# Residual sum on VectorE, routing in 32-column tiles, 2-byte counting and the first dense products among the routing, in a kernel of two transformer layers

## Chip, cores and metric

The kernel runs on one core of a Trainium2 chip. The metric is the device time of one execution in microseconds (us). TensorE multiplies matrices and leaves its results in PSUM, VectorE works on rows of tiles, ScalarE evaluates functions such as Exp and Gelu from tables that have to be loaded, GpSimd does elementwise work and issues indirect DMAs, and SyncE issues the plain ones.

## What is computed

The input is 32 x 64 = 2048 tokens of width 128, in float32. Six stages follow one another, each added to its input: cross attention, linear attention with a small MLP, a mixture of four attention experts, a second cross attention, an attention with relative positions, and a last block. Only the last block matters here:

```
hidden = x + attention(layernorm(x)) @ proj          # causal over the 32 batch rows
xn     = layernorm(hidden)                           # with weight and bias
probs  = softmax(xn @ router)                        # 8 experts
top_p, top_i = top_k(probs, 2);  top_p = top_p / sum(top_p)
# each expert takes its first 640 tokens, in token order
y[e]   = gelu(xn[tokens of e] @ w1[e]) @ w2[e]       # 128 -> 512 -> 128
result = hidden + sum over the token's experts of top_p * y
return x + result
```

The last line is the residual over the whole block: the output is the sum of the block's input X, of H (`hidden`) and of the experts' results.

## The kernel before, in words

The 2048 tokens are 16 tiles of 128. Each stage is a block with one instruction stream per engine; streams meet only through semaphores, each stream runs in its written order, and a block begins when all engines have left the one before. The order of work is written out by hand.

`stage_causal` is the attention of the last block. At its end VectorE takes four groups of four tiles in turn: `finish(g)` adds the projection to the rows and makes H (semaphore `H`), `group_stats` takes mean and variance, GpSimd turns the variance into a factor (L2609, L2611), and `group_norm` (helper line L229) writes the normed rows, one group behind. TensorE then turns a group of rows (`nturn(g)`, L2718), ScalarE copies them with weight and bias into `XnT` (L2789), and TensorE multiplies them with the router (`route(g)`, L2724): one product of 128 tokens by 8 experts for each tile, 4-byte numbers. Written order on TensorE: `nturn(0)`, `nturn(1)`, `route(0)`, `nturn(2)`, `route(1)`, `nturn(3)`, `route(2)`, `route(3)`. VectorE copies the 128 columns of logits out of PSUM at L2845, the last work of the block. GpSimd, behind its four factors, adds H to X, group by group (L2614).

`stage_moe` holds the experts. Experts 0 and 1 are "dense": all tokens go through them in place, eight units u of 512 tokens (e = u // 4, g = u % 4). `dense_up(u)` is four products of 512 columns into the four banks `up_bank(f)` (L3057), ScalarE applies Gelu into `dT` (L3041), `dense_down(u)` sums 16 products (L3066), and VectorE's `weigh_dense(u)` adds the result times its gate to X (L2978). Experts 2 to 7 are "sparse": their rows are scattered to a buffer in device memory by 32 indirect DMAs of GpSimd (L3025), loaded expert by expert (SyncE, L2898), turned (`turn(i)`, L3091), scaled by VectorE (L2990), multiplied up (L3109) and down (L3120), weighed (L3005) and scattered back (L3030); the sums come back at the end (L2917, L2921) and are added to X (L3012, L3018).

Where a token goes is worked out at the start of the block: VectorE ranks the logits, marks the chosen experts in `sel` (L2944) and normalises the gates (L2953 to L2956); TensorE counts, for each token, how many before it chose the same expert (`positions`, L3073 and L3076: one product with the strict triangle `tri`, 15 with `ones`); from the counts VectorE makes the slots (L2959 to L2968, semaphore `placed`), and GpSimd's scatters start. TensorE's written order is `dense_up(0)`, `positions`, `dense_up(1)` to `dense_up(3)`, then for each unit u `dense_down(u)`, `dense_up(u + 4)`; `turn(0)` stands ahead of `dense_down(7)`, and the sparse experts follow. The weights of the dense experts are loaded during the attention (semaphore `dense`).

A 4-byte product shows as two records of TensorE in the trace.

Of the kernel before, what the change touches and what calls it, by code (L numbers as in the profile page):

```python
# [24 lines left out]
P = 128  # L25
# [97 lines left out]
def bc(ap, shape):  # L123
    return ap.broadcast_to(shape)
# [2399 lines left out]
def moe_ahead(K):  # L2524

    nc, es = K.nc, K.es
    K.late = K.sems(es, "moe_", "dense const")
# [5 lines left out]
    M.offs, M.spare = sb("offs", [P, TOPK, TILES, E1]), sb("spare", [P, TOPK, TILES])  # L2533
    M.logits, M.rows, M.affine = sb("logits", [P, TILES, E1]), sb("rows", [P, TILES, ROW7]), sb("affine", [D, 2])
    K.moe = M


def stage_causal(K):
# [5 lines left out]
    with ExitStack() as st:  # L2544
# [11 lines left out]
        SCALE = 1.0 / float(HD) ** 0.5  # L2556
        QT, KT = sb("QT", [D, TILES * P]), sb("KT", [D, TILES * P])
        Vbd = sb("Vbd", [P, TILES, NB, G, 4, HD + 1])
        RK = sb("RK", [P, 2, T2, NB, 8, S5])
        Pr, PT, mx = sb("P", [P, 2, UCOL]), sb("PT", [P, 2, UCOL]), sb("mx", [P, 2, 32])  # L2560
# [6 lines left out]
        with nc.Block() as block:  # L2567
# [9 lines left out]
            def _(pool):  # L2577
# [17 lines left out]
                pool.memset(A7.less[:, :, :, :].rearrange("p t a b -> p t (a b)")[:, :, bass.ds(0, E1, E1 + 1)], 0.0)  # L2595
                pool.tensor_scalar(A7.sparse[:, :], w("expert"), float(DENSE), None, ALU.is_ge)
                for k in range(TOPK):
                    pool.tensor_scalar(A7.spare[:, k, :], w("token"), float(SLOTS + k * N), None, ALU.add).then_inc(
                        late["const"], 1)
# [6 lines left out]
                for g in range(GROUPS):  # L2606
# [4 lines left out]
                    pool.tensor_tensor(rs7[:, cols], rs7[:, cols], K.nhalf[:, cols], ALU.pow).then_inc(n7["rstd"], 1)  # L2611
                for g in range(GROUPS):
                    tiles = slice(g * GT, (g + 1) * GT)
                    pool.tensor_tensor(K.X[:, tiles, :], K.X[:, tiles, :], K.H[:, tiles, :], ALU.add)  # L2614

            @block.tensor
            def _(pe):
# [103 lines left out]
                def route(g):  # L2721
                    pe.wait_ge(n7["copied"], g + 1)
                    for t in range(g * GT, (g + 1) * GT):
                        last = pe.matmul(K.psO[:, t * E1:(t + 1) * E1], K.XnT[:, t * P:(t + 1) * P], w("rw5"), start=True,  # L2724
                                         stop=True)
                    return last

                pe.transpose(K.psM[:, 0:P], row("ln2w"), K.ident)
                pe.transpose(K.psM[:, P:2 * P], row("ln2b"), K.ident).then_inc(n7["cols"], 1)
                nturn(0)  # L2730
                for g in range(1, GROUPS):
                    nturn(g)
                    route(g - 1)
                route(GROUPS - 1).then_inc(n7["logits"], 1)

            @block.scalar
            def _(act):
# [49 lines left out]
                for g in range(GROUPS):  # L2787
                    act.wait_ge(n7["turned"], g + 1)
                    act.activation(K.XnT[:, g * GT * P:(g + 1) * GT * P], psV[g % 2], ACT.Identity, bias=affine[:, 1:2],  # L2789
                                   scale=affine[:, 0:1]).then_inc(n7["copied"], 1)  # L2790

            @block.vector
# [55 lines left out]
def stage_moe(K):  # L2848
# [8 lines left out]
    with ExitStack() as st:  # L2857
        s = K.sems(st, "e7_", "chain shifted exped counted summed placed scattered dh dgelu dy dyout xin0 xin1 w1in0 "
                              "w1in1 w2in0 w2in1 turned xT h gelu y yout back0 back1 back2 back3 loaded0 loaded1 loaded2 loaded3 last0 last1 last2 last3 added stored")
        sb = lambda n, sh, dt=F32: st.enter_context(nc.sbuf_tensor("e7_" + n, sh, dt))  # L2860
        mx, ex, rank = sb("mx", [P, TILES]), sb("ex", [P, TILES, E1]), sb("rank", [P, TILES, E1])
        sel, pick = sb("sel", [P, TILES, E1]), sb("pick", [P, TOPK, TILES, E1])
        slot, picked = sb("slot", [P, TOPK, TILES, E1]), sb("picked", [P, TOPK, TILES])
        into, gate = sb("into", [P, TOPK, TILES], U32), sb("gate", [P, TILES, DENSE])
        dT = sb("dT", [P, 4, FC, 512])
        xin, xT = sb("xin", [P, 2, R, ROW7]), sb("xT", [D, 2, CAP])
# [4 lines left out]
        psH = [K.psS[1], K.psT]  # L2871
        up_bank = lambda f: K.psS[f // 2][:, (f % 2) * 512:(f % 2 + 1) * 512]
        down_bank = lambda u: K.psT[:, (u % 2) * 512:(u % 2 + 1) * 512]
# [5 lines left out]
        with nc.Block() as block:  # L2879
# [50 lines left out]
            def _(dve):  # L2930
# [39 lines left out]
                def weigh_dense(u):  # L2970
                    e, g = divmod(u, 4)
                    dve.wait_ge(s["dy"], u + 1)
                    if e == 0:
                        dve.wait_ge(s["placed"], 1)
                    wait(dve, s["dyout"], u - 3)
                    for i in range(4):
                        t = 4 * g + i
                        last = dve.scalar_tensor_tensor(K.X[:, t, :], down_bank(u)[:, i * D:(i + 1) * D],  # L2978
                                                        gate[:, t, e:e + 1], K.X[:, t, :], ALU.mult, ALU.add)
                    last.then_inc(s["dyout"], 1)  # L2980
# [16 lines left out]
                for i in range(NS):  # L2997
# [9 lines left out]
                dve.wait_ge(s["dyout"], UNITS)  # L3007
                for g in range(4):
# [24 lines left out]
            @block.scalar  # L3033
            def _(act):
                act.wait_ge(s["shifted"], 1)
                act.activation(ex[:, :, :], ex[:, :, :], ACT.Exp).then_inc(s["exped"], 1)
                for u in range(UNITS):
                    wait(act, s["dy"], u - 3)
                    for f in range(FC):
                        act.wait_ge(s["dh"], FC * u + f + 1)  # L3040
                        act.activation(dT[:, u % 4, f, :], up_bank(f), ACT.Gelu).then_inc(s["dgelu"], 1)  # L3041
                for i in range(NS):
                    par = i % 2
                    wait(act, s["y"], R * (i - 1))
                    for f in range(FC):
                        act.wait_ge(s["h"], FC * i + f + 1)
                        act.activation(hT[:, par, f, :], psH[f % 2][:, 0:CAP], ACT.Gelu).then_inc(s["gelu"], 1)  # L3047

            @block.tensor
            def _(pe):  # L3050
                def dense_up(u):
                    if u >= UNITS:
                        return
                    e, g = divmod(u, 4)
                    for f in range(FC):
                        wait(pe, s["dgelu"], FC * (u - 1) + f + 1)
                        pe.matmul(up_bank(f), M.w1[:, e, f * P:(f + 1) * P], K.XnT[:, g * 512:(g + 1) * 512], start=True,  # L3057
                                  stop=True).then_inc(s["dh"], 1)

                def dense_down(u):  # L3060
                    e, g = divmod(u, 4)
                    pe.wait_ge(s["dgelu"], FC * (u + 1))
                    wait(pe, s["dyout"], u - 1)
                    for i in range(4):
                        for f in range(FC):
                            last = pe.matmul(down_bank(u)[:, i * D:(i + 1) * D], dT[:, u % 4, f, i * P:(i + 1) * P],  # L3066
                                             M.w2[:, e, f, :], start=(f == 0), stop=(f == FC - 1))
                    last.then_inc(s["dy"], 1)

                def positions():  # L3070

                    pe.wait_ge(s["counted"], 1)
                    last = pe.matmul(pos, w("tri"), sel[:, :, :], start=True, stop=False, skip_group_check=True)  # L3073
                    for t in range(TILES - 1):
                        n = TILES - 1 - t
                        last = pe.matmul(pos[:, t + 1:, :], w("ones"), bc(sel[:, t:t + 1, :], [P, n, E1]), start=False,  # L3076
                                         stop=(n == 1), skip_group_check=True)
                    last.then_inc(s["summed"], 1)

                pe.wait_ge(K.late["dense"], 32)  # L3080
                dense_up(0)
                positions()
                for u in range(1, 4):
                    dense_up(u)
# [9 lines left out]
                for u in range(UNITS):  # L3094
                    if u == UNITS - 1:
                        pe.wait_ge(s["dgelu"], FC * UNITS)
                        turn(0)
                    dense_down(u)
                    dense_up(u + 4)
# [90 lines left out]
```

## Time and profile before

| | us |
|---|---|
| median of 3 runs | 1049.34 |
| lowest and highest run | 1047.14, 1051.15 |
| the profiled execution: its own time | 1048.41 |
| the profiled execution: span from first to last instruction | 1046.6 |
| mean granted clock of TensorE in it | 0.954 |
| busy in the span: TensorE | 951.4 (91%) |
| busy in the span: VectorE, ScalarE, GpSimd | 645.6, 518.7, 458.5 |

All times of the trace are counted from the span's start. The granted clock is a share of 2.4 GHz: 1.00 is 2.4, 0.50 is 1.2 GHz, and a value between is a mean over a stretch that saw both. In a timeline a row is: start, duration, engine, line, operation, output and inputs, shapes, count, and in brackets the idle time of the engine ahead of it and what ended it. Rows of neighbouring instructions of one line are merged into one.

### The profile page before, as it was taken

To read this page: it belongs to the slowest core of one execution; us is meant where nothing else is said; L and a number is where in the kernel's file an instruction comes from. 1 tells how busy PE (TensorE), PEld (TensorE's weight loads), DVE (VectorE), ACT (ScalarE), POOL (GpSimd) and SP (SyncE) were. 2 spreads that over 40 slices of the span, in tenths; PEclk is the share of its full clock that TensorE was granted. 3 is DMA by queue.
4 is the path that set the end of the run, shared out by engine and by line. 5 is a ranking of instruction groups with operands and counts; after the bars stand their busy time and mean duration, and the time that the engine had idled before them with its cause. 6 is when DMAs were issued, how large, how long until landed. Compare 5 with 4: busy or idle time off the path is not lost. (4 is left out here: it accounts for less than half of the span.)

```text
span 1046.6 us, 26820 instructions
## 1 busy us (share of the span) xinstructions
PE 951.4 (91%) x10835; PEld 723.0 (69%) x10835; DVE 645.6 (62%) x1312; ACT 518.7 (50%) x1071; POOL 458.5 (44%) x505
## 2 busy tenths in 40 slices
PE   6999999999778878999999999989899788799993
PEld 5788888888556667888887666664365456668772
DVE  4555665556536648667788788855699576712334
ACT  3655555555335336666666566645455447242221
POOL 2322332433222536667768343413244375365343
PEclk9999999999899879999999999989999799699997
DMA  9300070000000010000000000006942100112326
GB/s 297 133 1 1 2 203 2 2 1 2 1 1 1 1 41 2 3 2 2 3 2 3 1 2 3 2 3 215 388 124 82 34 11 3 41 45 73 94 95 184
DMA packets 46490, 55.05 MB, mean 53 GB/s; under 512 B 4416, under 2 KB 38720, under 8 KB 45856
## 3 DMA queue, kind: packets, MB, share of 16 engines
q1 hardware_dynamic: 44384, 49.07, 14.9%
q0 software_dynamic: 1984, 4.26, 1.2%
q8 instruction: 88, 1.44, 0.6%
q14 instruction: 34, 0.28, 0.1%
HBM read 30.13 MB, written 23.19 MB: 51 GB/s over the span
## 5 line engine op out<-in xcount | busy, mean ns | idle before, releaser
L595 POOL TENSOR_TENSOR c_P<-c_P,c_rl 128x1024 f32<-128x1024 f32 x32 | 60.7, 1896 | 130.5 <-DVE c_rl L816 130.5
L1831 ACT COPY e_PT<-probsT 128x512 f32<-128x512 f32 x128 | 68.9, 591 | 82.7 <-PE probsT L1664 82.6
L683 PEld LDWEIGHTS mixed<-c_xs,c_AQ 128*128 128x128 f32 x512 | 66.0, 197 | 34.3 <-issue 34.2
L813 DVE TENSOR_REDUCE c_rl<-c_P 128x8 f32<-128x1024 f32 x32 | 39.0, 1220 | 78.1 <-ACT c_P L364 78.1
L1840 ACT ACTIVATE e_P<-e_P 128x512 f32<-128x512 f32 x128 | 74.6, 640 | 0.9 <-DVE e_P L1945 0.5
L711 PE MATMUL mixed<-c_PT,c_cs 128*128 128x512 f32 x128 | 69.0, 621 | 4.9 <-ACT c_RT L777 3.1
L683 PE MATMUL mixed<-c_xs,c_AQ 128*128 128x128 f32 x512 | 71.2, 285 | 1.9 <-POOL c_xs L581 1.1
L777 ACT COPY c_RT<-mixed 128x512 f32<-128x512 f32 x64 | 37.5, 586 | 63.0 <-PE mixed L711 63.0
L1664 PE MATMUL probsT<-W,e_P 128*128 128x128 f32 x512 | 68.2, 277 | 0.0
L697 PE MATMUL scores<-ctxT,c_GT 128*128 128x128 f32 x512 | 63.6, 277 | 2.0 <-ACT XnT L479 1.2
L721 PEld LDWEIGHTS mixed<-c_VO,c_RT 128*128 128x128 f32 x512 | 60.1, 196 | 5.3 <-ACT c_RT L777 5.3
L721 PE MATMUL mixed<-c_VO,c_RT 128*128 128x128 f32 x512 | 61.8, 280 | 2.0 <-ACT c_RT L777 2.0
L1942 DVE TENSOR_REDUCE e_mx<-scores 128x16 f32<-128x1024 f32 x32 | 39.1, 1223 | 39.0 <-PE scores L1650 38.9
L697 PEld LDWEIGHTS scores<-ctxT,c_GT 128*128 128x128 f32 x512 | 59.6, 192 | 4.8 <-issue 4.7
L1664 PEld LDWEIGHTS probsT<-W,e_P 128*128 128x128 f32 x512 | 57.8, 142 | 0.6
L768 ACT COPY c_GT<-mixed 128x256 f32<-128x256 f32 x128 | 41.3, 376 | 28.5 <-PE mixed L683 28.5
L386 ACT COPY c_PT<-probsT 128x512 f32<-128x512 f32 x64 | 34.3, 593 | 38.7 <-PE probsT L376 38.7
L1755 PEld LDWEIGHTS mixed<-e_V,e_PT 128*64 128x64 f32 x1024 | 33.2, 140 | 26.4 <-ACT e_PT L1831 25.6
L353 DVE TENSOR_REDUCE c_mx<-scores 128x8 f32<-128x1024 f32 x32 | 38.5, 1203 | 18.8 <-PE scores L697 18.8
L1984 DVE TENSOR_REDUCE e_mx<-scores 128x8 f32<-128x1024 f32 x32 | 39.0, 1218 | 15.4 <-PE scores L1735 14.9
L3030 POOL DMA_INDIRECT hbm_results<-e_yo,e_ids x30 | 28.8, 960 | 44.1 <-DVE e_yo L3005 38.6
L2188 POOL TENSOR_TENSOR u_RK<-u_KT,W 128x1024 f32<-128x1024 f32 x16 | 30.4, 1902 | 39.0 <-PE scores L2265 36.2
(403 smaller groups left out, 2340.2 us busy)
## 6 DMA issues: line engine op xcount, KB each, us to landing
hbm_dist<-u_Z SPq DMA_DIRECT2D x16, 768.0 KB, 7.6
u_S<-hbm_dist SPq DMA_DIRECT2D x64, 128.0 KB, 2.7
hbm_results<-c_blank SPq DMA_DIRECT2D x1, 3072.0 KB, 15.3
e_w<-in_w SPq DMA_DIRECT2D x12, 256.0 KB, 2.7
e_dT<-hbm_results SPq DMA_DIRECT2D x12, 256.0 KB, 4.5
W<-in_wpack SPq DMA_DIRECT2D x1, 2489.0 KB, 13.9
hbm_slots<-c_blank SPq DMA_DIRECT2D x6, 350.0 KB, 6.6
e_xin<-hbm_slots SPq DMA_DIRECT2D x6, 350.0 KB, 3.7
```

What stands on the lines that cost most here:

```text
L595: pool.tensor_tensor(pr, pr, bc(rl[:, a.up, :].unsqueeze(2), [P, PAIRS, KEYS]), ALU.mult).then_inc(s["scaled"], 1)
L683: last = pe.matmul(bank[:, (h % 4) * P:(h % 4 + 1) * P], AQ[:, h, :], xs[:, a.par, :], start=True, stop=True)
L697: last = pe.matmul(K.psS[a.up][:, c * KEYS:(c + 1) * KEYS], GT[:, a.par, a.u, 2 * c:2 * c + 2, :].rearrange("p h q -> p (h q)"), K.ctxT[:, ...
L711: pe.matmul(K.psO[:, :], cs[:, a.up, :], at.PT[:, a.up, r * 512:(r + 1) * 512], start=True, stop=True).then_inc(s["read"], 1)
L721: last = pe.matmul(K.psO[:, 0:D], RT[:, a.par, h, :], VO[:, h, :], start=(h == 0), stop=(h == HEADS - 1))
L768: last = act.copy(GT[:, a.par, b, 4 * r:4 * r + 4, :], bank[:, :].rearrange("p (h b q) -> p h b q", h=4, b=TB)[:, :, b, :])
L813: dve.tensor_reduce(rl[:, a.up, :], at.P[:, a.up, :].rearrange("p (g k) -> p g k", g=PAIRS), AX.X, ALU.add).then_inc(s["chain"], 1)
L1664: last = pe.transpose(K.psT[:, i * P:(i + 1) * P], Pr[:, n % 2, i * P:(i + 1) * P], K.ident)
L1831: act.copy(PT[:, n % 2, half * 512:(half + 1) * 512], K.psT[:, half * 512:(half + 1) * 512]).then_inc(s["tcopied"], 1)
L1840: act.activation(Pr[:, n % 2, cols], Pr[:, n % 2, cols], ACT.Exp, scale=0.5 if n < TOTAL else CSCALE).then_inc(s["exped"], 1)
L1942: dve.tensor_reduce(top, sc, AX.X, ALU.max).then_inc(s["maxed"], 1)
L1984: dve.tensor_reduce(top, sc, AX.X, ALU.max).then_inc(s["maxed"], 1)
```

## The change

Six edits that belong together. GpSimd's addition of H to X leaves the attention block. VectorE does it instead in the experts' block, four tiles after each of the first four sparse experts; the results of dense expert 0 are now added to H, those of expert 1 to X. The router's product of a tile is split into four products of 32 tokens, each in its own 32 columns of the array. `sel`, `tri` and `ones` are 2-byte numbers (bfloat16) in the counting; the last two are cast by GpSimd during the attention. The four products of `dense_up(0)` move to the attention block, two after `route(0)` and two after `route(1)`, with their Gelu on ScalarE behind the copies of groups 1 and 2; TensorE's order in the experts' block is then `dense_up(1)`, `positions`, `dense_up(2)`, `dense_up(3)` and as before. For that, `dT` shares its memory with `QT`, `KT` and `RK` of the attention, which are dead by then.

```
 def moe_ahead(K):
+    M.shared = sb("shared", [P, 4 * (FFN // P) * 512])
+    M.dT = M.shared[:, :].rearrange("p (u f n) -> p u f n", u=4, f=FFN // P)
+    M.trib, M.onesb = mb("trib"), mb("onesb")
...
 # stage_causal, GpSimd
+                pool.tensor_copy(A7.trib[:, :], w("tri"))
+                pool.tensor_copy(A7.onesb[:, :], w("ones"))
...
-                for g in range(GROUPS):
-                    tiles = slice(g * GT, (g + 1) * GT)
-                    pool.tensor_tensor(K.X[:, tiles, :], K.X[:, tiles, :], K.H[:, tiles, :], ALU.add)
 # stage_causal, TensorE
                 def route(g):
                     pe.wait_ge(n7["copied"], g + 1)
                     for t in range(g * GT, (g + 1) * GT):
-                        last = pe.matmul(K.psO[:, t * E1:(t + 1) * E1], K.XnT[:, t * P:(t + 1) * P], w("rw5"), start=True,
-                                         stop=True)
+                        for c in range(4):
+                            lo = t * P + 32 * c
+                            last = pe.matmul(K.psO[32 * c:32 * c + 32, t * E1:(t + 1) * E1], K.XnT[:, lo:lo + 32], w("rw5"),
+                                             start=True, stop=True)
                     return last
+                def dense_up(f):
+                    if f == 0:
+                        pe.wait_ge(K.late["dense"], 32)
+                    pe.wait_ge(s["H"], f + 1)
+                    pe.matmul(A7.up_bank(f), A7.w1[:, 0, f * P:(f + 1) * P], K.XnT[:, 0:512], start=True,
+                              stop=True).then_inc(K.late["dh"], 1)
...
                     nturn(g)
                     route(g - 1)
+                    if g < GROUPS - 1:
+                        dense_up(2 * g - 2)
+                        dense_up(2 * g - 1)
 # stage_causal, ScalarE, behind the copy of group g
+                    if g in (1, 2):
+                        for f in (2 * g - 2, 2 * g - 1):
+                            act.wait_ge(K.late["dh"], f + 1)
+                            act.activation(A7.dT[:, 0, f, :], A7.up_bank(f), ACT.Gelu).then_inc(K.late["dgelu"], 1)
 # stage_moe
-        sel, pick = sb("sel", [P, TILES, E1]), sb("pick", [P, TOPK, TILES, E1])
+        sel = st.enter_context(nc.sbuf_tensor("e7_sel", [P, TILES, E1], BF16))
 # VectorE
+                    rows_of = K.X if e else K.H
...
+                    if i < 4:
+                        tiles = slice(4 * i, 4 * i + 4)
+                        dve.wait_ge(s["dyout"], UNITS)
+                        dve.tensor_tensor(K.X[:, tiles, :], K.X[:, tiles, :], K.H[:, tiles, :], ALU.add).then_inc(s["hsum"], 1)
 # ScalarE
-                for u in range(UNITS):
+                for u in range(1, UNITS):
 # TensorE
-                    last = pe.matmul(pos, w("tri"), sel[:, :, :], start=True, stop=False, skip_group_check=True)
+                    last = pe.matmul(pos, M.trib[:, :], sel[:, :, :], start=True, stop=False, skip_group_check=True)
...
-                pe.wait_ge(K.late["dense"], 32)
-                dense_up(0)
+                dense_up(1)
                 positions()
-                for u in range(1, 4):
+                for u in range(2, 4):
                     dense_up(u)
```

## Rows read from the trace of the kernel before

**Rows 1.** The page: granted clock of TensorE in 40 equal slices, in tenths.

```profile
PEclk9999999999899879999999999989999799699997
```

**Rows 2.** The chain that ended last, from 909 us: start, duration, what.

```profile
909.36 5.29 PE scores L3057 x8
...
914.87 3.25 PE mixed L3076 x30
918.12 10.40 PE scores L3057 x24
```

**Rows 3.** The timeline of all engines, end of the attention block.

```profile
890.28 0.23 POOL L2609 TENSOR_SCALAR n_rstd<-n_mv 128x4 f32<-128x4 f32 x1 [13.16 <-DVE n_mv L221]
...
896.06 1.11 PE L2718 MATMUL probsT<-W,r_rows 128*128 128x128 f32 x4 [2.26 <-DVE r_rows L229]
...
897.84 1.08 DVE L229 TENSOR_SCALAR r_rows<-H,n_mv,n_rstd 128x128 f32<-128x128 f32 x4
...
899.34 4.93 POOL L2614 TENSOR_TENSOR X<-X,H 128x512 f32<-128x512 f32 x4
899.40 4.95 DVE L229 TENSOR_SCALAR r_rows<-H,n_mv,n_rstd 128x128 f32<-128x128 f32 x4 [0.47 <-POOL n_rstd L2611]
...
904.40 1.11 PE L2718 MATMUL probsT<-W,r_rows 128*128 128x128 f32 x4 [2.80 <-DVE r_rows L229]
...
905.31 3.42 PE L2724 MATMUL mixed<-W,XnT 128*128 128x8 f32 x16
905.55 0.78 ACT L2789 ACTIVATE XnT<-probsT,r_affine 128x512 f32<-128x512 f32 x1 [4.64 <-PE probsT L2718]
908.76 0.29 DVE L2845 COPY r_logits<-mixed 128x128 f32<-128x128 f32 x1 [4.42 <-PE mixed L2724]
```

**Rows 4.** The same timeline, opening of the experts, up to the first sparse rows.

```profile
910.33 1.28 ACT L3041 ACT_TABLE_LOAD   x1
...
911.63 0.60 ACT L3041 ACTIVATE e_dT<-scores 128x512 f32<-128x512 f32 x1
...
913.27 0.23 DVE L2944 TENSOR_SCALAR e_sel<-e_rank 128x128 f32<-128x128 f32 x1
...
914.97 0.29 DVE L2956 TENSOR_TENSOR e_ex<-e_ex,e_mx 128x128 f32<-128x128 f32 x1
...
918.23 0.42 DVE L2959 TENSOR_TENSOR e_slot<-mixed,r_offs 128x256 f32<-128x256 f32 x1 [2.97 <-PE mixed L3076]
...
921.03 1.24 POOL L3025 DMA_INDIRECT hbm_slots<-r_rows,e_into  x1 [16.77 <-DVE e_into L2968]
...
960.44 0.96 POOL L3025 DMA_INDIRECT hbm_slots<-r_rows,e_into  x1 [0.30 <-issue]
962.73 7.08 SPq L2898 DMA_DIRECT2D e_xin<-hbm_slots  x3
...
966.99 0.58 PEld L3091 LDWEIGHTS scores<-W,e_xin 128*128 128x128 f32 x5
```

**Rows 5.** The tile of the sparse rows, 955 to 972 us: its three loads.

```profile
DMA to landing us min/median/max: 3.1/3.2/4.0
```

**Rows 6.** Windows: length, busy time and count of each engine, granted clock, DMA share, GB/s.

```profile
886.00:892.50 6.50, 6.43 (x31) 6.43 (x32) 4.18 (x21) 0.01 (x1) 1.50 (x4) 0.53 0.00 1
...
893.90:896.00 2.10, 0.00 (x0) 0.00 (x0) 2.06 (x13) 0.78 (x1) 0.82 (x2) 0.89 0.04 8
...
912.00:913.00 1.00, 1.00 (x3) 0.53 (x2) 0.99 (x1) 0.26 (x2) 0.00 (x0) 0.69 0.91 322
```

**Rows 7.** The timeline of TensorE, value products of the attention, in 32-column tiles.

```profile
837.16 1.43 PE L2630 MATMUL probsT<-W,XnT 128*32 128x32 f32 x128
```

**Rows 8.** One line's instructions, 2-byte products: count, duration in ns, min/median/max.

```profile
L2640 PE MATMUL scores<-u_tri,u_rep x16: 376/379/390, 849.0 to 874.4; 128*128 128x512 bf16 x16
```

**Rows 9.** The timeline of all engines, among the sparse experts and behind them.

```profile
986.54 0.17 DVE L2987 CAST e_ids<-e_xin 128x5 uint32<-128x5 f32 x1 [4.52 <-PE scores L3091]
...
1031.35 2.86 DVE L3012 TENSOR_TENSOR X<-X,e_dT 128x512 f32<-128x512 f32 x4
```

More of the change, by code:

```diff
@@ L2526, in moe_ahead @@
     nc, es = K.nc, K.es
-    K.late = K.sems(es, "moe_", "dense const")
+    K.late = K.sems(es, "moe_", "dense const dh dgelu")
     sb = lambda n, sh: es.enter_context(nc.sbuf_tensor("r7_" + n, sh, F32))
@@ L2533, in moe_ahead @@
     M.offs, M.spare = sb("offs", [P, TOPK, TILES, E1]), sb("spare", [P, TOPK, TILES])
+    M.shared = sb("shared", [P, 4 * (FFN // P) * 512])
+    M.dT = M.shared[:, :].rearrange("p (u f n) -> p u f n", u=4, f=FFN // P)
+    mb = lambda n: es.enter_context(nc.sbuf_tensor("r7_" + n, [P, P], BF16))
+    M.trib, M.onesb = mb("trib"), mb("onesb")
+    M.up_bank = lambda f: K.psS[f // 2][:, (f % 2) * 512:(f % 2 + 1) * 512]
     M.logits, M.rows, M.affine = sb("logits", [P, TILES, E1]), sb("rows", [P, TILES, ROW7]), sb("affine", [D, 2])
@@ L2556, in stage_causal @@
         SCALE = 1.0 / float(HD) ** 0.5
-        QT, KT = sb("QT", [D, TILES * P]), sb("KT", [D, TILES * P])
+        QT, KT = A7.shared[:, 0:TILES * P], A7.shared[:, TILES * P:2 * TILES * P]
         Vbd = sb("Vbd", [P, TILES, NB, G, 4, HD + 1])
-        RK = sb("RK", [P, 2, T2, NB, 8, S5])
+        RK = A7.shared[:, 2 * TILES * P:].rearrange("p (n x b h k) -> p n x b h k", n=2, x=T2, b=NB, h=8)
         Pr, PT, mx = sb("P", [P, 2, UCOL]), sb("PT", [P, 2, UCOL]), sb("mx", [P, 2, 32])
@@ L2857, in stage_moe @@
     with ExitStack() as st:
-        s = K.sems(st, "e7_", "chain shifted exped counted summed placed scattered dh dgelu dy dyout xin0 xin1 w1in0 "
+        s = K.sems(st, "e7_", "chain shifted exped counted summed placed scattered dy dyout hsum xin0 xin1 w1in0 "
                               "w1in1 w2in0 w2in1 turned xT h gelu y yout back0 back1 back2 back3 loaded0 loaded1 loaded2 loaded3 last0 last1 last2 last3 added stored")
@@ L2861, in stage_moe @@
         mx, ex, rank = sb("mx", [P, TILES]), sb("ex", [P, TILES, E1]), sb("rank", [P, TILES, E1])
-        sel, pick = sb("sel", [P, TILES, E1]), sb("pick", [P, TOPK, TILES, E1])
+        sel = st.enter_context(nc.sbuf_tensor("e7_sel", [P, TILES, E1], BF16))
+        pick = sb("pick", [P, TOPK, TILES, E1])
         slot, picked = sb("slot", [P, TOPK, TILES, E1]), sb("picked", [P, TOPK, TILES])
         into, gate = sb("into", [P, TOPK, TILES], U32), sb("gate", [P, TILES, DENSE])
-        dT = sb("dT", [P, 4, FC, 512])
+        dT, up_bank = M.dT, M.up_bank
         xin, xT = sb("xin", [P, 2, R, ROW7]), sb("xT", [D, 2, CAP])
@@ L2871, in stage_moe @@
         psH = [K.psS[1], K.psT]
-        up_bank = lambda f: K.psS[f // 2][:, (f % 2) * 512:(f % 2 + 1) * 512]
         down_bank = lambda u: K.psT[:, (u % 2) * 512:(u % 2 + 1) * 512]
@@ L2975, in weigh_dense @@
                     wait(dve, s["dyout"], u - 3)
+                    rows_of = K.X if e else K.H
                     for i in range(4):
                         t = 4 * g + i
-                        last = dve.scalar_tensor_tensor(K.X[:, t, :], down_bank(u)[:, i * D:(i + 1) * D],
-                                                        gate[:, t, e:e + 1], K.X[:, t, :], ALU.mult, ALU.add)
+                        last = dve.scalar_tensor_tensor(rows_of[:, t, :], down_bank(u)[:, i * D:(i + 1) * D],
+                                                        gate[:, t, e:e + 1], rows_of[:, t, :], ALU.mult, ALU.add)
                     last.then_inc(s["dyout"], 1)
@@ L3006, in _ @@
                             s["yout"], 1)
-                dve.wait_ge(s["dyout"], UNITS)
+                    if i < 4:
+                        tiles = slice(4 * i, 4 * i + 4)
+                        dve.wait_ge(s["dyout"], UNITS)
+                        dve.tensor_tensor(K.X[:, tiles, :], K.X[:, tiles, :], K.H[:, tiles, :], ALU.add).then_inc(s["hsum"], 1)
+                dve.wait_ge(s["hsum"], 4)
                 for g in range(4):
@@ L3036, in _ @@
                 act.activation(ex[:, :, :], ex[:, :, :], ACT.Exp).then_inc(s["exped"], 1)
-                for u in range(UNITS):
+                for u in range(1, UNITS):
                     wait(act, s["dy"], u - 3)
                     for f in range(FC):
-                        act.wait_ge(s["dh"], FC * u + f + 1)
-                        act.activation(dT[:, u % 4, f, :], up_bank(f), ACT.Gelu).then_inc(s["dgelu"], 1)
+                        act.wait_ge(K.late["dh"], FC * u + f + 1)
+                        act.activation(dT[:, u % 4, f, :], up_bank(f), ACT.Gelu).then_inc(K.late["dgelu"], 1)
                 for i in range(NS):
@@ L3055, in dense_up @@
                     for f in range(FC):
-                        wait(pe, s["dgelu"], FC * (u - 1) + f + 1)
+                        wait(pe, K.late["dgelu"], FC * (u - 1) + f + 1)
                         pe.matmul(up_bank(f), M.w1[:, e, f * P:(f + 1) * P], K.XnT[:, g * 512:(g + 1) * 512], start=True,
-                                  stop=True).then_inc(s["dh"], 1)
+                                  stop=True).then_inc(K.late["dh"], 1)
                 def dense_down(u):
                     e, g = divmod(u, 4)
-                    pe.wait_ge(s["dgelu"], FC * (u + 1))
+                    pe.wait_ge(K.late["dgelu"], FC * (u + 1))
                     wait(pe, s["dyout"], u - 1)
@@ L3072, in positions @@
                     pe.wait_ge(s["counted"], 1)
-                    last = pe.matmul(pos, w("tri"), sel[:, :, :], start=True, stop=False, skip_group_check=True)
+                    last = pe.matmul(pos, M.trib[:, :], sel[:, :, :], start=True, stop=False, skip_group_check=True)
                     for t in range(TILES - 1):
                         n = TILES - 1 - t
-                        last = pe.matmul(pos[:, t + 1:, :], w("ones"), bc(sel[:, t:t + 1, :], [P, n, E1]), start=False,
+                        last = pe.matmul(pos[:, t + 1:, :], M.onesb[:, :], bc(sel[:, t:t + 1, :], [P, n, E1]), start=False,
                                          stop=(n == 1), skip_group_check=True)
                     last.then_inc(s["summed"], 1)
-                pe.wait_ge(K.late["dense"], 32)
-                dense_up(0)
+                dense_up(1)
                 positions()
-                for u in range(1, 4):
+                for u in range(2, 4):
                     dense_up(u)
@@ L3095, in _ @@
                     if u == UNITS - 1:
-                        pe.wait_ge(s["dgelu"], FC * UNITS)
+                        pe.wait_ge(K.late["dgelu"], FC * UNITS)
                         turn(0)
```

## The prediction

> **What bounds the kernel now.** I read the chain that ended last first, in order of time. From 909.36 us to the end it lies on TensorE almost without a gap: the up products of the first dense unit (5.29 us), the 30 records of the counting sums (3.25), three more units of up products (10.40) and on through the dense and the sparse experts [rows 2]. The slices of the page show TensorE's clock at full speed but for a few stretches, one of them just ahead of this chain [rows 1]. So I read the timeline on both sides of 909.36, the end of the attention block and the opening of the experts [rows 3, 4], and the windows of the clock there [rows 6]. Three things stand out.
>
> First, the end of the attention block is slowed by a collision. VectorE scales four tiles of rows in 1.08 us, but the last four take 4.95 us, exactly while GpSimd adds the residual (4.93 us) [rows 3]. TensorE waits 2.80 us for them, then turns, and the 16 records of the last two groups of routing take 3.42 us.
>
> Second, a queue runs beside the chain and nearly touches it. GpSimd issues 32 scatters from 921.03 to 960.44; at 962.73 SyncE issues the load of the first sparse expert's rows, and TensorE reaches the transposes of these rows at 966.99 [rows 4]. Of the three loads in that stretch one took 3.2 us to land, one 3.1 and one 4.0 [rows 5]. The first of a queue should be the quicker of the two issued together: 962.73 + 3.2 = 965.9. So TensorE came 1.05 us after the rows (between 0.25 and 1.15 by 4.0 and 3.1). Whatever makes TensorE faster by more than that turns into a wait, unless the scatters start earlier too.
>
> Third, the granted clock. In 886.0 to 892.5 it is 0.53 on average, so it is at 1.2 GHz until about 892.1 and at 2.4 after; TensorE had then worked since 886.07, 6.0 us. In 893.9 to 896.0 TensorE does nothing and the mean is 0.89: it fell at about 895.5, some 1.6 us into the idleness. It rose again at about 912.6, after 3.3 us of unbroken work since 909.36 [rows 2, 6]. The whole routing ran at 1.2 GHz.
>
> **The change, part by part.** The end of the attention block, up to the start of the experts' block. The transposes of group 1 start at 896.06 as before. The routing of group 0 follows 0.91 us later (as 905.31 follows 904.40) [rows 3]. It is now 16 products in column tiles, 32 records. The nearest row is the value products, 128 records of 32-column tiles in 1.43 us, 11 ns each, mostly at 2.4 GHz [rows 7]; at 1.2 I take twice that, 0.7 us, against 1.71 (half of 3.42). So dense up 0 and 1 start at 897.7. A record of theirs takes 0.433 us at 2.4 GHz (10.40 / 24) [rows 2], 0.867 at 1.2; four records end at 901.1. The transposes of group 2 wait for nothing any more and end near 902.0, the routing of group 1 near 902.5. With the residual gone, VectorE's last rows are ready at 899.40 + 1.08 = 900.5 instead of 904.35. Dense up 2 and 3 take 1.73 us at 2.4 GHz, to 904.3, the last transposes 0.7, ScalarE's copy 0.78 with 0.1 of signals, the last routing 0.35 and 0.25 to drain: 906.5. The copy of the logits (0.29) and the step to the next block (909.05 to 909.36) make 907.15 against 909.36: 2.2 us earlier. This takes the clock to rise at about 902, after the longer of the two stretches seen. If it rises at 899.4, after the shorter, the same sum gives 3.6; if it stays at 1.2 GHz through the routing, it gives -0.3 (dense up 2 and 3 cost 3.47, and each later step twice). I take 2.2.
>
> The tiles are the part for which a rule speaks against the change. The Trainium skill (TensorEngine Tiling, Instruction Overhead) gives every matmul an overhead of some 60 cycles and advises against splitting a dimension that is small already; by that, as an estimate, 32 records at 25 ns would take 0.8 us where the row gives 0.35, and the sum would be 0.45 us less for the last group. What a routing that is no shorter would do is the fourth rival.
>
> ScalarE's share: the Gelu of dense up (0.60 each) and a table load (1.28) [rows 4] fit in its idle 4.64 us ahead of the last copy [rows 3]; the last Gelu ends about when the last transposes do, so I charge nothing, 0.6 us if it is late. At the opening of the experts the Exp needs its table back, 1.28 us, and Gelu again 1.28. The exponentials ended 0.97 us after the block's start (the load behind them begins at 910.33) and will end at 2.25; VectorE's selection, which goes ahead of their use, ends at 4.14. The first Gelu of dense up 1 is then free at about 3.6 and is waited for at about 6. Without that cover each costs 1.28. GpSimd's two casts lie in its idle 13.16 us ahead of the variances [rows 3].
>
> The opening of the experts, from the block's start to the slots. Before, the slots were computed at 918.23, 8.87 after the start: behind dense up 0 (5.29, cold clock) and the counting (3.25) [rows 2, 4]. Now dense up 1 takes 3.44 at 2.4 GHz, and the selection is ready at 913.50 - 909.36 = 4.14. The counting is 16 products in 2-byte numbers. Such products have one record each (two in each of eight units, 16 records) [rows 8], where 4-byte ones have two (30 for 15). At most 16 x 0.108 = 1.73 us, so 5.9 to 6.0 with a signal; VectorE's gates end at 915.26, 5.90 after the start, so faster counting would bring no more. The slots move by 8.87 - 6.0 = 2.85 us. If the clock starts low, dense up 1 takes 5.29 and the gain is 1.85.
>
> The scatters thus start 2.2 + 2.85 = 5.05 us earlier, and their pace of 1.26 us (39.41 / 31) is GpSimd's own. TensorE gains more: 2.2, 2.8 on the counting, and one unit of 3.47 fewer in this block: 8.47. The rows of the first sparse expert come 5.05 earlier, and with the 1.05 that TensorE was late before, their transposes start 6.1 us earlier, after a wait of 8.47 - 6.1 = 2.4 us. Queued behind this wait on TensorE are the last dense down products and all sparse experts, up to the end of the kernel; they keep their length.
>
> The wait has a price. The clock fell after 1.6 us of idleness [rows 6], so I expect it to fall here, and to stay low for 3.3 to 6.0 us of work; half of that is lost, 1.65 to 3.0. I take 1.65. If it does not fall, nothing is lost.
>
> The residual on VectorE: four adds of about 0.72 us (2.86 / 4), one after each of the first four sparse experts, where VectorE idles 4.52 us for TensorE [rows 9]. Cost nothing; 2.9 us in all without that cover. The dense sums go to H rather than X at the same size: nothing.
>
> Sum: 2.2 + 2.85 + 1.05 - 1.65 = 4.45 us. The bounds together are -0.3 + 1.85 + 0.25 - 3.0 = -1.2 and 3.6 + 2.85 + 1.15 = 7.6.
>
> **The rivals.** (1) The clock survives the wait. The wait is only 0.8 us longer than the idleness after which it fell: gain 6.1. (2) The rows are never late, and TensorE's own path sets the time: gain 8.47. Against it speaks the slack of about 1 us. (3) The clock stays at 1.2 GHz through the routing, as it did before; there transposes and 8-column products stood between the gaps, and now dense products fill them. Gain 4.45 - 2.5 = 1.95. (4) The tiled routing is no shorter than the old: groups 0 and 1 delay the dense products by about 1 us each, part of it regained by an earlier rise, and the last group costs 0.5 more. Gain about 4.45 - 1.6 = 2.85. (5) Slower than before: after the wait the clock stays low through the first sparse experts. It decides from 12.2 us at 1.2 GHz on (half of it is the 6.1). Before, it once stayed low for 17 us, from 895.5 to 912.6, while TensorE's work had gaps; that would cost 8.5 and make the kernel 2.4 us slower. Against it: the clock stays full in the slices of the sparse experts, with the small gaps that they have [rows 1].
>
> **How the numbers follow.** The profiled execution took 1048.41 us, the median of the runs is 1049.34, 0.93 above it. The forecast is 1048.41 - 4.45 = 1043.96 by the profile, 1044.9 from the median, and I give the latter. In the same way: (1) 1043.2, (2) 1040.9, (3) 1047.4, (4) 1046.5, (5) 1051.7. Chances: forecast 0.44, (1) 0.20, (2) 0.04, (3) 0.14, (4) 0.08, (5) 0.06, anything else 0.04. About 0.5% (5.25 us) is what a measurement of this kernel can tell from no change. Below 1044.1 lie three tenths of the forecast, four fifths of (1) and all of (2): faster 0.33. Slower by as much needs 23 us of low clock: 0.05 with the unnamed. The same: 0.62. The range takes in (1), (3), (4) and nearly (2): 1041.0 to 1048.8.
>
> **What would show it.** VectorE's last rows at about 1.1 us; the block's start at 907; the first scatter 5 us earlier; an idle TensorE of 2 to 3 us ahead of the transposes of the first sparse rows, with their load as releaser; a granted clock of half speed right behind it. The prediction is wrong if TensorE does not wait there, if the dense products in the routing run at 1.2 GHz to the end, or if VectorE's adds delay a sparse expert.

## The result, and the profile after

The changed kernel took 1040.39 us in the median of its first four runs, against 1048.90 for the kernel before beside them: a ratio of 0.9927 [0.9902, 0.9952]. Two later measurements, on two different chips, gave 0.9943 [0.9922, 0.9965] and 0.9927 [0.9898, 0.9957] (medians 1043.23 and 1042.48). The mean of the three, 0.9932, is 7.1 us of 1048.9. The forecast was 4.45.

The profiled execution (1042.96 us, span 1041.1) was the slowest of its four, and VectorE's first sum into H came at 890.70, 2.5 us later than before, with the same work ahead of it but for GpSimd's two casts and the shared memory. So all stretches below are counted from that sum.

The timeline of the changed kernel at the end of the attention block answers to [rows 3]:

```profile
890.70 0.69 DVE L2850 TENSOR_TENSOR H<-scores,H 128x512 f32<-128x512 f32 x1 [3.33 <-PE scores L2698]
...
898.57 0.66 PE L2722 MATMUL probsT<-W,r_rows 128*128 128x128 f32 x4 [2.26 <-DVE r_rows L229]
...
899.16 0.62 PE L2730 MATMUL mixed<-W,XnT 128*32 128x8 f32 x32
...
899.71 3.40 PE L2738 MATMUL scores<-XnT,r_w 128*128 128x512 f32 x4
...
901.91 1.12 DVE L229 TENSOR_SCALAR r_rows<-H,n_mv,n_rstd 128x128 f32<-128x128 f32 x4 [0.47 <-POOL n_rstd L2618]
...
903.84 1.99 PE L2738 MATMUL scores<-XnT,r_w 128*128 128x512 f32 x4
...
905.66 0.60 PE L2722 MATMUL probsT<-W,r_rows 128*128 128x128 f32 x4
...
907.18 0.44 PE L2730 MATMUL mixed<-W,XnT 128*32 128x8 f32 x32 [0.55 <-ACT XnT L2805]
907.70 0.29 DVE L2865 COPY r_logits<-mixed 128x128 f32<-128x128 f32 x1 [4.67 <-PE mixed L2730]
```

The collision is gone: VectorE's last rows take 1.12 us, not 4.95. They are ready at 903.03, and TensorE, busy with dense products until then and beyond, turns them at 905.66 without a wait. The first two dense products run at 1.2 GHz (3.40 us for four records), the next two at 2.4 (1.99). A routing of a group takes 0.62 or 0.44 us.

The opening of the experts answers to [rows 4]:

```profile
908.25 1.28 ACT L3061 ACT_TABLE_LOAD   x1 [1.13 <-PEq L2572]
...
908.29 3.67 PE L3082 MATMUL scores<-XnT,r_w 128*128 128x512 f32 x8 [0.67 <-PEq L2572]
...
909.55 0.31 ACT L3061 ACTIVATE e_ex<-e_ex 128x128 f32<-128x128 f32 x1
...
912.20 0.23 DVE L2964 TENSOR_SCALAR e_sel<-e_rank 128x128 bf16<-128x128 f32 x1
...
912.55 0.65 PE L3101 MATMUL mixed<-e_sel,r_onesb 128*128 128x120 bf16 x15
...
913.90 0.29 DVE L2976 TENSOR_TENSOR e_ex<-e_ex,e_mx 128x128 f32<-128x128 f32 x1
...
914.23 0.42 DVE L2979 TENSOR_TENSOR e_slot<-mixed,r_offs 128x256 f32<-128x256 f32 x1
...
917.03 1.24 POOL L3050 DMA_INDIRECT hbm_slots<-r_rows,e_into  x1 [15.16 <-DVE e_into L2988]
```

The slots follow right behind VectorE's gates, without a wait for the counting. And the chain that ended last, which lay on TensorE before, now runs through the scatters and the load of the first sparse rows:

```profile
955.20 0.96 POOL hbm_slots L3050
956.46 2.28 DMA hbm_slots<-r_rows,e_into
958.76 3.33 DMA e_xin<-hbm_slots
962.23 0.74 PE scores L3115 x5
962.97 3.59 PE probsT L3091 x32
```

Windows of the changed kernel around the wait (length, busy and count of TensorE first, granted clock third from the end):

```profile
899.50:902.50 3.00, 3.00 (x26) 1.43 (x21) 2.49 (x14) 2.42 (x3) 1.26 (x2) 0.50 0.00 0
...
958.90:962.20 3.30, 0.01 (x1) 0.00 (x0) 1.13 (x4) 0.00 (x0) 0.00 (x0) 1.00 0.71 197
962.20:966.40 4.20, 4.17 (x38) 4.20 (x39) 1.09 (x3) 0.00 (x0) 0.00 (x0) 1.00 0.33 79
```

TensorE waits 3.3 us, and in this execution its clock does not fall. VectorE's adds stand in idle time, as forecast: behind the first one VectorE still idles 3.92 us for TensorE (the timeline among the sparse experts):

```profile
977.10 0.68 DVE L3031 TENSOR_TENSOR X<-X,H 128x512 f32<-128x512 f32 x1
981.71 0.17 DVE L3008 CAST e_ids<-e_xin 128x5 uint32<-128x5 f32 x1 [3.92 <-PE scores L3115]
```

### The profile page after: what moved, and what is told of

It is laid out like the page before. It is cut to its first block and busy times, and to the rows that moved or that the text cites. A ratio compares the mean times of both kernels' runs of the same rounds, so it can differ in the third digit from the quotient of the medians.

```text
span 1041.1 us, 26985 instructions
## 1 busy us (share of the span) xinstructions
PE 944.2 (91%) x10915; PEld 713.0 (68%) x10915; DVE 644.9 (62%) x1316; ACT 520.7 (50%) x1073; POOL 454.1 (44%) x503
```

## The experiments

Each stretch below is read from one trace of each kernel: from the first sum into H to the start of the experts' block (VectorE's first instruction), from there to the slots, from there to the first weight load of the first sparse rows' transposes, and the sum of these three. The next column goes on from there to the first up product of the sparse experts (4.2 us at 2.4 GHz with a dense unit in between; 2.4 to 2.5 where that unit stands ahead of the transposes, in the last three rows). Ratios are to the kernel before, measured beside it; kernels measured on different chips are compared by them.

| kernel | H to block | to slots | to transposes | sum | then to products | ratio [interval] |
|---|---|---|---|---|---|---|
| before | 21.18 | 8.87 | 48.76 | 78.81 | 4.23 | 1 |
| before, second trace | 21.18 | 10.17 | 48.76 | 80.11 | 4.23 | one execution |
| changed | 17.59 | 5.94 | 47.97 | 71.50 | 4.18 | 0.9927 [0.9902, 0.9952] |
| changed, second | 18.99 | 5.93 | 48.01 | 72.93 | 5.56 | 0.9943 [0.9922, 0.9965] |
| changed, third | 17.56 | 5.94 | 48.09 | 71.59 | 4.19 | 0.9927 [0.9898, 0.9957] |
| dense products back | 15.65 | 6.49 | 48.77 | 70.91 | 4.23 | 0.9933 [0.9907, 0.9960] |
| half of the scatters | 17.52 | 5.94 | 44.41 | 67.87 | 4.23 | 0.9890 [0.9867, 0.9914] |
| residual alone | 18.21 | 9.99 | 48.77 | 76.97 | 4.22 | 0.9973 [0.9951, 0.9995] |
| residual back | 18.89 | 5.94 | 48.02 | 72.85 | 7.07 | 0.9952 [0.9937, 0.9967] |
| tiles back | 17.25 | 6.02 | 48.00 | 71.27 | 5.80 | 0.9954 [0.9936, 0.9972] |
| 4-byte counting back | 17.71 | 8.03 | 47.84 | 73.58 | 5.81 | 0.9960 [0.9942, 0.9978] |
| wait filled | 16.21 | 5.94 | 47.98 | 70.13 | 2.49 | 0.9898 [0.9875, 0.9922] |
| wait filled, second | 18.34 | 5.93 | 48.08 | 72.35 | 2.40 | 0.9903 [0.9874, 0.9931] |
| wait filled, split | 15.03 | 6.16 | 48.90 | 70.09 | 2.49 | 0.9899 [0.9869, 0.9929] |

**The changed kernel again** (no edit).

> The changed kernel once more, for its time and for a second trace. Theory Q (the queue of 32 scatters now sets the time): TensorE waits 2 to 3.5 us for the first sparse rows in this trace too, and the time is 1040 to 1043 us. The clock at that wait: if it falls in this execution, the 3.3 to 6 us behind it run at 1.2 GHz and this execution is 1.6 to 3 us longer than one in which it does not. Theory T (TensorE's own work sets the time): the wait was chance, none here.

1043.23 us. The wait is there again, 3.36 us, and here the clock falls in it. Windows and timeline of TensorE in this execution:

```profile
958.50:961.00 2.50, 0.07 (x1) 0.00 (x0) 1.13 (x4) 0.00 (x0) 0.00 (x0) 1.00 0.57 144
961.00:962.00 1.00, 0.08 (x1) 0.11 (x2) 0.00 (x0) 0.00 (x0) 0.00 (x0) 0.70 1.10 318
962.00:964.50 2.50, 2.50 (x12) 2.50 (x13) 1.09 (x3) 0.00 (x0) 0.00 (x0) 0.50 0.06 18
```

```profile
961.92 1.30 PE L3115 MATMUL scores<-W,e_xin 128*128 128x128 f32 x5 [3.36 <-DMA e_xin<-hbm_slots]
963.02 4.59 PE L3091 MATMUL probsT<-r_w,r_shared 128*128 128x128 f32 x32
967.45 1.25 PE L3133 MATMUL scores<-e_xT,e_w 128*128 128x512 f32 x4
```

From the transposes to the first sparse products it takes 5.53 us (961.92 to 967.45) against 4.15 in the first trace (962.23 to 966.38): the fall costs 1.4 us, a little under the 1.6 to 3 expected. A wait of the same length lets the clock fall in one execution and not in another. The kernels with the residual, the tiles or the 4-byte counting back wait at the same place, 3.37, 2.42 and 2.26 us, and the clock fell in or just behind the wait in each of their traces: 2.9, 1.6 and 1.6 us more up to the products than 4.18. That makes four falls in six traces.

**Dense products back at the opening.**

```
-                    if g < GROUPS - 1:
-                        dense_up(2 * g - 2)
-                        dense_up(2 * g - 1)
...
-                dense_up(1)
+                dense_up(0)
                 positions()
-                for u in range(2, 4):
+                for u in range(1, 4):
```

> The changed kernel with dense up 0 and its Gelu back at the opening of the experts. Theory Q: TensorE has 3.3 us to spare at the first sparse rows, so a unit of 3.4 us more there costs nothing, while the routing, without the dense products in it, ends about 1.5 us earlier: 1039 to 1041 us against 1040.4, with almost no wait left. Theory T: TensorE has one unit of 3.5 us more on its path: 1043 to 1044. The rival on the clock (the dense products keep the clock up and that is the gain): the routing and the opening run at 1.2 GHz and the time is 1043 or more.

The edit also moves ScalarE's Gelu of that unit and the wait for the weights. 1041.57 us beside 1043.23, with overlapping intervals: the dense products in the routing bring nothing that can be measured. The routing ends 1.9 us earlier without them, the slots come 0.5 later, and TensorE reaches the transposes without a wait, some 0.8 us behind their rows (load issued at 956.86, 3.2 to 3.3 us to land):

```profile
950.41 10.88 PE L3084 MATMUL probsT<-r_w,r_shared 128*128 128x128 f32 x96
961.13 0.71 PE L3109 MATMUL scores<-W,e_xin 128*128 128x128 f32 x5
```

This holds for theory Q. The clock did run low through the routing and the opening there, as the rival said (0.62 us for the tiled routing, 5.84 for the first dense products), but it did not make the kernel slower.

**Half of the scatters.**

```
-                    for k in range(TOPK):
+                    for k in range(1):
                         pool.indirect_dma_start(...)
-                sp.wait_ge(s["scattered"], 16 * TILES * TOPK)
+                sp.wait_ge(s["scattered"], 16 * TILES)
```

> The changed kernel with the 16 scatters of the first choice only; those of the second choice are left out, so half of the sparse experts' work runs on blank rows. Theory Q: the queue ends 20 us earlier, TensorE does not wait at all, and the time falls by the wait of 3.3 us, to about 1037. Theory T: TensorE sets the time, nothing changes: 1040.4.

1036.92 us, 6.3 under the changed kernel beside it. TensorE does not wait, and the transposes come 3.6 us earlier after the slots (44.41 against 48.01). That is the wait; the rest of the 6.3, the price of the fallen clock among it, was not separated. The queue is the bound of the changed kernel.

**The wait filled.**

```
                 for u in range(UNITS):
-                    if u == UNITS - 1:
-                        pe.wait_ge(K.late["dgelu"], FC * UNITS)
-                        turn(0)
                     dense_down(u)
                     dense_up(u + 4)
+                pe.wait_ge(K.late["dgelu"], FC * UNITS)
+                turn(0)
...
-                for u in range(UNITS - 1):
+                for u in range(UNITS):
                     weigh_dense(u)
                 rows_in(0)
-                weigh_dense(UNITS - 1)
```

> The changed kernel with the transposes of the first sparse rows behind the last dense down products, on TensorE and on VectorE. Theory Q: the wait of 3.3 us is filled with 3.6 us of dense products; what follows is the transposes and 1.4 us of VectorE's scaling in the open, so about 1.8 us less, 1038.6. Theory T: no wait to fill, the scaling comes into the open: 1.5 to 2 us more, 1042.

1038.45 us, 4.8 us under the changed kernel beside it, where 1.8 were expected. In the timeline the dense products of the last units are now one run (x128), the transposes follow without a wait, and VectorE's scaling is in the open (1.67 us):

```profile
945.82 14.45 PE L3090 MATMUL probsT<-r_w,r_shared 128*128 128x128 f32 x128
960.11 0.71 PE L3114 MATMUL scores<-W,e_xin 128*128 128x128 f32 x5
962.49 1.35 PE L3131 MATMUL scores<-e_xT,e_w 128*128 128x512 f32 x4 [1.67 <-DVE e_xT L3011]
```

From the start of the block to the sparse products it takes 56.41 us in both traces of this kernel. The changed kernel takes 58.09 and 58.22 where its clock stays up, so the filling itself saves 1.7 to 1.8 as expected, and 59.50 where the clock fell, 3.1 more. The remainder of the 4.8 is not explained. The chain that ended last lies on TensorE again from the counting on and holds no scatter.

**Residual alone.** The kernel before with `pool.tensor_tensor(K.X, K.X, K.H)` of the attention moved to VectorE as in the change, nothing else.

> The kernel before with the residual moved to VectorE and nothing else. Theory C (the collision at the end of the attention cost what it seemed to): the last rows are ready 3.9 us earlier, but the last two groups of routing (3.4 us at 1.2 GHz) stay, so the experts' block starts 2.5 to 3 us earlier and the time falls by as much, to about 1045 against 1047.6. Rival R: the whole gain of the change is this part: 1041. Rival V: VectorE's four adds delay the sparse experts and give 2.9 us back: 1047.6.

0.9973, 2.8 us, as theory C says, though the interval reaches from 0.5 to 5.1. The rows are quick, and the last routing of 3.42 us follows at once:

```profile
896.83 1.11 DVE L229 TENSOR_SCALAR r_rows<-H,n_mv,n_rstd 128x128 f32<-128x128 f32 x4 [0.47 <-POOL n_rstd L2611]
...
899.77 3.42 PE L2721 MATMUL mixed<-W,XnT 128*128 128x8 f32 x16
```

**Residual back on GpSimd**, in the changed kernel.

> The changed kernel with the residual back on GpSimd. Theory C: VectorE's last rows take 4.9 us again and are ready about 3.8 us later, but TensorE was busy with dense products until 2.2 us after them, so the start of the experts moves by 1.6 us only and the time with it: about 1.6 us above the changed kernel. Rival R: the whole gain goes, 1046 or more. Rival V: no adds among the experts, nothing lost: the time of the changed kernel.

0.9952 against 0.9932: 2.1 us, but the intervals overlap. The collision is back in full, yet in this trace it costs the start of the block nothing: the rows are ready at 898.42 + 4.97 = 903.39, and TensorE comes from its dense products to their transposes at 903.45:

```profile
898.36 4.95 POOL L2621 TENSOR_TENSOR X<-X,H 128x512 f32<-128x512 f32 x4
898.42 4.97 DVE L229 TENSOR_SCALAR r_rows<-H,n_mv,n_rstd 128x128 f32<-128x128 f32 x4 [0.47 <-POOL n_rstd L2618]
...
903.45 0.66 PE L2725 MATMUL probsT<-W,r_rows 128*128 128x128 f32 x4
...
960.09 1.30 PE L3113 MATMUL scores<-W,e_xin 128*128 128x128 f32 x5 [3.37 <-DMA e_xin<-hbm_slots]
...
967.12 1.25 PE L3131 MATMUL scores<-e_xT,e_w 128*128 128x512 f32 x4
```

The block starts 18.89 us after H, as in the second trace of the changed kernel (18.99), where the first dense products were as slow (3.78 us in both). In the first trace of the changed kernel TensorE turned the last rows from 14.96 us after H on; with the collision they come 16.19 after it and would, by estimate, have cost 1.2 there. So the collision's price in the changed kernel hangs on the clock, and the 2.1 us are not shown to be its price.

**Tiles back to one product.**

```
-                        for c in range(4):
-                            lo = t * P + 32 * c
-                            last = pe.matmul(K.psO[32 * c:32 * c + 32, ...], K.XnT[:, lo:lo + 32], w("rw5"), ...)
+                        last = pe.matmul(K.psO[:, ...], K.XnT[:, t * P:(t + 1) * P], w("rw5"), ...)
```

> The changed kernel with the router's product of a tile in one piece again. Theory Q with the tiles as the trace shows them (32 records in 0.44 to 0.62 us): groups 0 and 1 take 1 and 0.5 us more, the last one 0.5 more, all ahead of the start of the experts, so 1.5 to 2 us more than the changed kernel. Rival (tiles bring nothing on 8 columns): the same time.

By the time, inconclusive: the ratio, 0.9954, is 2.3 us above the mean of the changed kernel, but the intervals overlap. By the trace, the block starts 0.3 us earlier than in the first trace of the changed kernel, but here the clock was at 2.4 GHz through the whole routing (granted clock 1.00). The trace of the filled wait, whose routing is that of the changed kernel, has the same clock there and starts its block 16.21 us after H, against 17.25. With like clocks, in one trace each, the tiles bring 1.0 us, less than the 1.5 to 2 expected. In the trace of tiles back, group 0 takes 0.96 us, and the last two groups run as one:

```profile
897.95 0.96 PE L2728 MATMUL mixed<-W,XnT 128*128 128x8 f32 x8
...
904.04 2.14 PE L2728 MATMUL mixed<-W,XnT 128*128 128x8 f32 x16
```

In the trace of the filled wait:

```profile
898.34 0.44 PE L2730 MATMUL mixed<-W,XnT 128*32 128x8 f32 x32
```

**4-byte counting back.**

```
-                    last = pe.matmul(pos, M.trib[:, :], sel[:, :, :], ...)
+                    last = pe.matmul(pos, w("tri"), sel[:, :, :], ...)
...
```

`ones` and `sel` go back to 4-byte numbers with it.

> The changed kernel with 4-byte numbers in the counting. Theory Q: the counting takes 3.4 us in place of 0.7 and ends about 7.7 us after the block's start, 1.8 us behind the gates; the scatters start 1.8 us later and the time is 1.8 us above the changed kernel. Theory T (TensorE's own work sets the time): 2.7 us more. Rival: the counting was hidden behind VectorE: the same time.

0.9960, 2.9 us above the mean, with overlapping intervals. In the trace the slots come 2.1 us later, behind a wait for the counting:

```profile
913.37 3.41 PE L3101 MATMUL mixed<-e_sel,W 128*128 128x120 f32 x30
...
916.89 0.42 DVE L2979 TENSOR_TENSOR e_slot<-mixed,r_offs 128x256 f32<-128x256 f32 x1 [2.13 <-PE mixed L3101]
```

**Three kernels on one chip**: the changed one, the one with the filled wait, and the latter with only two dense products left in the routing (`if g == 1` in place of `if g < GROUPS - 1`, and the other two ahead of `dense_up(1)`).

> The changed kernel beside the two below, on the same chip: 1041 to 1043 us, about 0.6% under the kernel before. The trace again has a wait of 2.5 to 3.5 us ahead of the first sparse rows; whether the clock falls in it differs from execution to execution.

> The transposes of the first sparse rows behind the last dense down products, once more: 1.8 us under the changed kernel by the filled wait, and some tenths more where the clock would have fallen in it. If the first result was chance, the same time as the changed kernel.

> As the kernel above, but only two dense products stay among the routing; the other two of that unit open the experts, ahead of dense up 1. Theory Q: the routing ends about 1.5 us earlier, and at the opening TensorE has room for two products before the counting is due (1.7 + 3.5 us against 5.9 less 0.7), so the scatters start 1.5 us earlier and the time falls by 1.5 us more: 3.3 us under the changed kernel. Rival (the opening has no room, since ScalarE loads its tables twice before the first Gelu): the counting comes late and the 1.5 us are lost again: the time of the kernel above.

1042.48, 1039.27 and 1038.30 us. The filled wait is again below the changed kernel, by 3.2 us. The intervals of the ratios overlap here, but in the first measurement each of its six runs (1035.93 to 1039.33) lies below each of the seven of the changed kernel (1041.04 to 1044.26). The split adds nothing that can be measured. Its block starts 1.2 us earlier than that of the filled wait with the same clock (15.03 us after H against 16.21, both at 2.4 GHz through the whole routing), and the opening has the room: six dense products take 5.51 us and the slots still come 6.16 after the start. But the first sparse products come 57.55 us after that start, against 56.41. TensorE is the later one, as with the filled wait already, and the chain holds no scatter:

```profile
954.93 9.39 PE probsT L3090 x84
964.35 1.12 DVE X L2999 x4
965.47 0.08 DVE e_ids L3008
```

So neither the expected 1.5 us nor the rival's late counting: once the wait is filled, TensorE's own path is the bound, and the split gained nothing.

**The kernel before again** (no edit).

> The kernel before once more, for a second trace of it: how far its own stretches vary with the clock. In the first trace 21.2 us lie between VectorE's first sum into H and the start of the experts, 8.9 from there to the slots, 48.8 from the slots to the first sparse rows' transposes. If the first trace was typical, these come again within 0.5 us; if the clock makes them, the first lies between 20 and 22.5 and the second between 7.5 and 10, and the sum of 78.8 within 2 us.

Its one execution took 1046.22 us, beside 1049.26 for another of the same kernel. The first stretch comes again to the hundredth, 21.18. The second is 10.17, not 8.87, just beyond the range expected: the clock stayed low longer, and the same eight records take 6.58 us where the first trace has 5.29 [rows 2].

```profile
906.94 6.58 PE L3057 MATMUL scores<-XnT,r_w 128*128 128x512 f32 x8 [0.63 <-PEq L2567]
...
917.10 0.42 DVE L2959 TENSOR_TENSOR e_slot<-mixed,r_offs 128x256 f32<-128x256 f32 x1 [4.26 <-PE mixed L3076]
```

## Why the prediction was right, and where it was not

The mechanism was the forecast one, with one step taken as certain that is not. The collision went, the scatters started earlier and became the bound, and TensorE waits for the first sparse rows (2.4 us forecast, 3.3 to 3.4 measured). The direction was right; the size was too small, 4.45 us for 7.1, and the case of more than 0.5% had only 0.33. Term by term, from the three traces of the changed kernel and the two of before:

- The start of the block: 2.2 forecast; 3.6, 2.2 and 3.6 measured. The case of 3.6, which I gave for an early rise, came in two traces of three. In the profiled one the clock was still high for the transposes of group 1 and fell only in the middle of the routing behind them.
- The slots: the new stretch was right to a tenth (6.0 forecast, 5.94 measured). The old one was taken from one execution, 8.87, in which the clock had risen 3.3 us into the block; the second trace and the kernel with the residual alone have 10.17 and 9.99. So 2.85 was forecast, and 2.9 to 4.2 are gained.
- The late rows: 1.05 forecast, 0.7 to 0.8 measured (48.76 to 47.97 and 48.09).
- The clock at the wait: -1.65 forecast. It fell in one trace of three and cost 1.4 there; in the other two it stayed up, which was rival (1), with a chance of 0.20. In the three other kernels with this wait it fell each time and cost 1.6 to 2.9. So the size of a fall was costed right; taking it as certain is the step that missed. How often it falls is not settled by six traces.

With the means of the three traces the sum is 3.1 + 3.6 + 0.75 - 0.5 = 6.95, and 7.1 were measured. Most of what was missing in the forecast is thus the clock, in three places: it fell later and rose earlier in the routing than I took it to in two of three traces, the 8.87 of the kernel before was its quick case, and it did not always fall at the wait. With the falls of all six traces (-1.25 on average) the sum would be 6.2; the measured ratio does not tell these two apart.

The time: 1040.39 of the first measurement lies 0.6 us under the range, 1043.23 and 1042.48 inside it.

Two parts were costed right: the adds on VectorE cost nothing, and the two table loads at the opening are hidden (the exponentials end at 909.86, 1.57 us after the start). The Trainium skill (ScalarE: Activation LUTs, What ACT_TABLE_LOAD costs) gives a switch 1283 ns of load and 1380 of drain; the load is the same here, 1.28 us, but the Exp starts 0.02 us behind it and shows no drain; the measurement decides.

Rivals (2), (3) and (4) did not come: TensorE waits, the clock rises during the dense products, and the tiled routing is short. A routing of a group took 0.44 us at 2.4 GHz, 27.5 ns for each of its 16 products or 14 for each of the 32 records. The Trainium skill (TensorEngine Tiling, Instruction Overhead) gives a matmul some 60 cycles, by estimate 25 ns at 2.4 GHz: counted by products the measurement agrees, counted by records, as the forecast did, it does not, and no run here tells which to count. What is split here is the 128 tokens of a tile, not the 8 experts, so the prediction was wrong to hold the Trainium skill's advice against splitting a small dimension against the change. The tiles bring 1.0 us in two traces with like clocks; in the time their share stays open. Rival (5) was seen in no trace.

What the forecast did not say, and could have: with the queue as the bound, the dense products among the routing are worth nothing. They free 3.5 us on an engine that then waits 3.3, and delay the block's start by 1.9 us or more. That they pay once the wait is filled is likely, from 0.9898 and 0.9903 there against 0.9933 with the dense products back, but those intervals overlap, and no run fills the wait without them.

## What to carry to other kernels

When an edit speeds up one of two paths that meet, compute both and look at the meeting point: what is gained beyond the slower path becomes a wait, and the next edit is to put work into that wait (here a reordering, 3 to 5 us more). Once it is filled, look again: here the bound went back to TensorE. A stretch that depends on the clock should be taken from more than one trace before it enters a sum, on the side of before too, and two kernels should be compared stretch by stretch in traces with the same clock.

## What was not expected of the hardware

The 15 products in 2-byte numbers took 0.65 us, 43 ns each, against 3.41 us for the same products in 4-byte numbers (two records each): a factor of five. And the same wait of TensorE left the clock at 2.4 GHz in two executions (3.32 and 3.44 us), while it fell to 1.2 in or just behind the wait in four (3.36, 3.37, 2.42 and 2.26 us).
